# Gate logits turned by float32 matmuls with sixteen identity columns instead of full transposes

**Profiler page.** One profiled execution on the slowest core, in us unless ns is written; L12 is line 12 of the kernel. 1 busy time (PEld: TensorE's weight loads), 2 busy tenths in 40 slices (PEclk: granted clock), 3 DMA queues, 4 the chain that ended last, 5 costly groups with the idle time before them and its releaser, 6 DMA issues.

```text
span 945.6 us, 12343 instructions
## 1 busy us (share of the span) xinstructions
PE 873.7 (92%) x3936; PEld 712.0 (75%) x3936; DVE 763.6 (81%) x1695; ACT 419.6 (44%) x716; POOL 381.3 (40%) x665
## 2 busy tenths in 40 slices
PE   6466449998999999999999999999999999999998
PEld 6456337877888888887888888888788888888876
DVE  6767968869898897988989889898888988877663
ACT  2373334544445444454444544445444454443431
POOL 8889774444242442424324244242442424110000
PEclk9987869999999999999999999999999999999999
DMA  6865432136453352533525335263352533421302
GB/s 163 181 150 137 143 88 41 33 76 146 84 141 100 95 152 67 142 100 92 151 68 146 107 83 152 64 153 98 90 151 68 149 94 93 104 63 54 88 13 75
DMA packets 74904, 99.22 MB, mean 105 GB/s; under 512 B 44083, under 2 KB 44083, under 8 KB 69840
## 3 DMA queue, kind: packets, MB, share of 16 engines
q1 hardware_dynamic: 49080, 89.01, 36.8%
q0 software_dynamic: 25760, 9.42, 5.0%
HBM read 55.06 MB, written 25.60 MB: 85 GB/s over the span
## 4 chain that ended last, share of the span: by engine, by line
PE 80%; DVE 8%; POOL 5%; issue 3%; DMA 2%; SPq 1%; ACT 0%; POOLq 0%; DVEq 0%
PE ps L1510 27%; PE ps L1548 22%; PE ps L1472 22%; PE ps L1541 4%; PE ps L1567 2%; POOL x_tile L449 1%; SPq L345 1%; PE ps L1400 1%; DMA x_tile<-in_x,node_u 1%; PE ps L1478 1%; PE ps L1556 1%; DVE z_tile L1056 1%; DVE blocks L1068 1%; PE ps L1446 1%; DVE same L878 1%
## 5 line engine op out<-in xcount | busy, mean ns | idle before, releaser
L510 POOL TENSOR_TENSOR sc<-st 125x4 f32<-125x4 f32 x40 | 10.2, 255 | 331.8 <-DVE st L1047 188.0
L1548 PE MATMUL ps<-w_lo,h_hi 128*125 128x512 f32 x320 | 126.3, 395 | 0.0
L1548 PE MATMUL ps<-w_hi,h_hi 128*125 128x512 f32 x320 | 126.0, 394 | 0.0
L1548 PE MATMUL ps<-w_hi,h_lo 128*125 128x512 f32 x320 | 126.0, 394 | 0.0
L1510 PE MATMUL ps<-xT_hi,w_hi 128*128 128x500 f32 x380 | 107.3, 396 | 5.2 <-issue 3.4
L1115 DVE TENSOR_TENSOR x_tile<-ps,x_tile 125x512 f32<-125x512 f32 x80 | 54.3, 682 | 70.7 <-PE ps L1548 68.9
L536 POOL DMA_INDIRECT u_tile<-edge_sums,table_row x76 | 98.6, 1298 | 28.0 <-issue 21.8
L678 ACT ACTIVATE xn_tile<-x_tile,sc 125x512 f32<-125x512 f32 x80 | 58.7, 805 | 113.6 <-POOL sc L563 107.5
L715 ACT ACTIVATE h_hi<-hid 128x500 fp32r<-128x500 f32 x80 | 48.5, 626 | 122.0 <-DVE hid L1120 122.0
L1510 PE MATMUL ps<-xT_hi,w_lo 128*128 128x500 f32 x380 | 102.5, 391 | 0.0
L1510 PE MATMUL ps<-xT_lo,w_hi 128*128 128x500 f32 x380 | 101.2, 387 | 0.0
(11 more groups left out here) (215 smaller groups left out, 1816.0 us busy)
## 6 DMA issues: line engine op xcount, KB each, us to landing
xn_tile<-blocks SPq DMA_DIRECT2D x304, 64.0 KB, 2.0
x_tile<-in_x SPq DMA_DIRECT2D x20, 896.0 KB
z_tile<-blocks SPq DMA_DIRECT2D x272, 64.0 KB
out<-x_tile SPq DMA_DIRECT2D x19, 896.0 KB
edge_sums<-sums SPq DMA_DIRECT2D x4, 672.0 KB
x_tile<-in_x SPq DMA_DIRECT2D x20, 104.0 KB
out<-x_tile SPq DMA_DIRECT2D x19, 104.0 KB
edge_sums<-sums SPq DMA_DIRECT2D x4, 448.0 KB
```

What stands on the lines that cost most here:

```text
L510: tt(t[0:P, 0, :], stats[0:P, :, 1], stats[0:P, :, 4], ALU.add).then_inc(done, 1)
L1548: op = t.matmul(ps[0:P, ffn2_bank(g, j), :], lhs[:, m, j * P:(j + 1) * P], rhs[:, m, :], start=False, stop=m == MC - 1 and n == 2)
```

**Starting point.**

| | before |
|---|---|
| median of 3 runs | 947.09 us |
| the profiled execution, its own time | 947.35 us |
| its span in the profile | 945.6 us |
| mean granted TensorE clock | 0.973 |
| TensorE matmuls (PE), busy | 873.7 us (92%), 3936 instructions |
| TensorE weight loads (PEld), busy | 712.0 us (75%), 3936 instructions |
| VectorE (DVE), busy | 763.6 us (81%) |
| ScalarE (ACT), busy | 419.6 us (44%) |
| GpSimd (POOL), busy | 381.3 us (40%) |
| share of the chain that ended last | PE 80%, DVE 8%, POOL 5% |

**Task.**

```python
x = x + _L0_gnn_ref(_layernorm(x, axis=-1), edge_index, L0_gnn_W, L0_gnn_b)
x = x + _L0_ffn_ref(_layernorm(x, axis=-1)[None], ...)[0]

# in _L0_ffn_ref, H = 512, F = 32, E = 16, SHARED = 2, TOP_K = 4
gate_probs = jax.nn.softmax(x @ gate_w.T, axis=-1)
top_v, top_i = jax.lax.top_k(gate_probs, TOP_K)
top_v = jax.nn.softmax(top_v, axis=-1)
combine = jnp.einsum('tk,tke->te', top_v, jax.nn.one_hot(top_i, E, dtype=x.dtype))
for e in range(E):
    routed = routed + combine[:, e:e + 1] * _mlp(x, re_w1[e], re_b1[e], re_w2[e], re_b2[e])
return (routed + shared).reshape(b, s, h)
```

**Modification.** Each of the four transposes of `turn_logits` (moving operand: all 128 columns of the float32 identity) becomes an ordinary float32 matmul with the same stationary operand (128 rows by 125 columns of `logits_f`) and 16 columns of the identity. The results stand side by side in 64 columns of the PSUM bank, and the VectorE copy reads them from there; it moves as many elements as before.

```diff
@@ gate_probs (VectorE)
                 dve.wait_ge(lg_turned, g + 1)
-                v.tensor_copy(lg[0:P, :, 0:E], ps[0:P, SMALL, :].rearrange("p (j e) -> p j e", e=128)[:, :, 0:E]).then_inc(gated, 1)
+                v.tensor_copy(lg[0:P, :, 0:E], ps[0:P, SMALL, 0:J * E].rearrange("p (j e) -> p j e", e=E)).then_inc(gated, 1)
@@ turn_logits (TensorE)
                 for j in range(J):
-                    op = t.transpose(ps[0:P, SMALL, j * 128:(j + 1) * 128], logits_f[:, j * P:(j + 1) * P], ident[:, :])
+                    op = t.matmul(ps[0:P, SMALL, j * E:(j + 1) * E], logits_f[:, j * P:(j + 1) * P], ident[:, 0:E],
+                                  start=True, stop=True)
                 op.then_inc(lg_turned, 1)
```

**Outcome.** New time over old: 1.0089, so slower.

The change made the kernel slower: 955.43 us (median of 4 runs, 955.11 to 957.7) against 947.0 us (4 runs of before), a ratio of 1.0089 with a 95% interval of 1.0073 to 1.0105, or +8.4 us. The mean granted TensorE clock of the four runs was 0.957 to 0.973.

The account below looks back on a forecast made before the run. The prediction took TensorE to bound the kernel where the change acts: 8 x 0.109 = 0.87 us a call against 0.44, so +0.43 us, +8.6 us over 20 calls, giving 955.5 us; range 949.4 to 957.5 us.

Parts of the forecast that it names:

- TensorE bounds the kernel where the change acts: Between calls of turn_logits the chain of waits stays on TensorE matmuls; the four transposes stand in it with 0.44 us.
- Two passes for each matmul: In turn_logits each ordinary float32 matmul takes two passes, so a call goes from four passes to eight.
- About 0.11 us a pass with 16 moving columns as with 80: In turn_logits, 16 columns cost about 0.11 us a pass, like line 1422's 80 moving columns at 0.109 us.
- The load is what bounds the pass: In turn_logits a pass is bound by its weight load of 125 stationary columns, not by its moving columns.
- The size: Each turn_logits call takes 0.87 us against 0.44, +0.43 us; 20 calls give +8.6 us, one or two early ones may vanish.
- The strongest way to the other side: turn_logits passes run at 0.07 us like line 1428's transposes: +0.12 us a call, 949.5 us; within 0.3% had chance 0.12.

**Why the prediction was right.**

The prediction was 955.5 us, from a sum of +8.6 us: 8 passes of 0.109 us a call in place of 4 of 0.11 us. Measured were 955.43 us, +8.4 us. The main cause: in this kernel an ordinary float32 matmul runs as two passes, each with its own load of the 125 stationary columns, where the float32 transpose runs as one, and the load, not the moving columns, is what such a short pass costs.

- **TensorE bounds the kernel where the change acts.** Right from the third of the 20 calls of `turn_logits` on, and at the first; the second is told under the size. In steady state the distance between two calls was 39.53 us before and 39.96 us after, and the chain of waits ran over TensorE matmuls alone, so the added 0.43 us of each of these calls went to the end.
- **Two passes for each matmul.** Right. The trace has 160 records in place of 80 for the same 80 instructions. With both operands made float32r, and all else as in the change but for one small copy, there were 80 records again and the kernel took 946.28 us (ratio to before 0.9995, interval 0.9984 to 1.0005). With the old transposes merely issued twice it took 955.9 us (1.0094, 1.0076 to 1.0112), as much as the change. So the number of passes is the cause, and nothing in the kind of matmul or in VectorE's read.
- **About 0.11 us a pass with 16 moving columns as with 80.** Right. With all 128 identity columns in the ordinary matmul the kernel took 955.24 us, the change with 16 took 955.43. The saving that the change was to live on, 112 of 128 moving columns, was worth nothing.
- **The load is what bounds the pass.** Right for these matmuls, and shown with the stationary columns. Eight loads in a row started 0.057 us apart with 64 stationary columns and 0.108 us apart with 125, both in kernels in which TensorE idled 0.35 us first; that is 0.8 ns a column, and 128 columns in place of 125 added another 0.8 ns a column. With 16 of the 128 rows loaded the loads came no closer together, 0.108 us. The Trainium skill, "TensorE: Matmul & The Clock Gate", section "LDWEIGHTS (loading the stationary operand)", gives a load P / 1.2 ns with P its columns, an estimate of 104 ns for 125 of them, and says that rows do not count. The trace agrees on both for ordinary float32 matmuls (0.109 us with 128 rows, 0.108 us with 16), but not for four transposes early in the kernel before, which have 16 rows by 128 stationary columns and ran at 0.07 us a pass.
- **The size.** The bare sum was 20 x 0.43 = 8.6 us, and the prediction allowed for one or two early calls to vanish in waits for VectorE. One did in the profiled executions: around the second call the chain of waits lies on VectorE, and the kernel with the change trailed the old one by 2.76 us before that call and by 2.77 us after it. The ratio's interval reaches from +6.9 to +9.9 us, so one call more or less is below what the runs resolve, and that 955.5 and 955.43 us agree so closely is in part luck. The profiled spans, 10.4 us apart, are no better measure: 1.55 us of that came from a stretch ahead of the first call, at a granted clock of 0.83 against 1.00.
- **The strongest way to the other side, 949.5 us, failed, and in its reason too.** It took 0.07 us a pass from those four early transposes, which move 16 columns, and noted as the difference that they load only 16 stationary rows. Loading only the 16 rows with logits gave no cheaper pass, and the kernel became slower still, 962.36 us (1.0165, 1.0148 to 1.0182). Nor does the speed lie in their 128 stationary columns alone: ordinary matmuls with 128 columns took 956.15 us. What makes those four transposes fast was not settled.

**What to carry to other kernels.**

Count passes before columns: here a short matmul cost TensorE the load of its 125 stationary columns, and an ordinary float32 matmul paid that twice where a transpose or a float32r matmul paid it once. To cheapen a turn like this one, cut the passes, not the moving operand; even so the one-pass form with 16 columns only drew level with the kernel before (946.28 us). And price it by the spacing of starts or the distance between repetitions in the chain: the durations of single records went down here (272 to 260 ns) while the cost doubled.

**What the runs showed that was not expected.**

A stationary operand of fewer rows or columns, put between the full ones of layer 1, cost TensorE an idle time of 0.35 us before its first load, in all 20 calls (7.0 us): so it was with 16 rows and with 64 columns, and not with 125 or 128 columns and 128 rows. With 64 columns the cheaper passes and the idle time nearly cancelled (955.07 us against 955.43 with the change); with 16 rows, where nothing was saved, the kernel lost a further 0.30 us a call to the change (40.26 against 39.96 us). The Trainium skill, "TensorEngine Tiling (Array Packing)", section "Key Properties", says that changing the tiling mode drains TensorE. The trace agrees, if both shapes are taken for other modes, and the price here is the 0.30 us a call. It may hang on what stands ahead: the four early transposes with 16 rows, behind matmuls of 80 moving columns, show no more than 0.1 us of idle time.

With 128 stationary columns the loads of transposes showed 0.14 us and those of ordinary float32 matmuls 0.19 us. In the kernel before, loads of two groups of transposes and their timeline or chain:

```profile
L1428 PEld LDWEIGHTS ps<-ident,gate_n x4: 134/136/138, 94.9 to 95.1; 16*128 16x128 f32 x4
94.93 0.32 PEld L1428 LDWEIGHTS ps<-ident,gate_n 16*128 16x128 f32 x4
L1556 PEld LDWEIGHTS ps<-ident,comb x80: 137/140/145, 180.7 to 919.6; 125*128 125x128 f32 x80
504.24 0.43 PE ps L1556 x4
```

Both have the short load. The first group moves 16 columns, and its loads start (0.32 - 0.136) / 3 = 0.06 us apart; the second, `turn_comb`, moves 125 and takes 0.43 / 4 = 0.11 us a pass. So the short load alone does not make a transpose fast, and since rows did not count in ordinary matmuls, the few moving columns may be what does. If so, a transpose with 128 stationary columns gains from fewer moving ones where the matmuls tried here did not. No run tested this.
